# Masking the scores of a two-sequence tile: from a seventh matrix product to a table added by VectorE

## The chip, the cores and the metric

The kernel runs on one core of a Trainium2 chip. The metric is the device time of one execution in microseconds; the median of three runs is given. Engines go by the names of the profile: PE is TensorE (PEld its weight loads), DVE is VectorE, ACT is ScalarE, POOL is GpSimd, SP is SyncE, which here issues DMAs.

## The reference

The layer is a gated cross-attention followed by a gated mixture-of-experts network, in fp32. There are 32 sequences of 64 tokens and width 256. Cut to what matters here:

```python
x   = x + tanh(g_xattn) * xattn(layernorm(x), k_cache=ctx, v_cache=ctx)
x   = x + tanh(g_ffn)   * moe(layernorm(x))      # 8 experts, top 2, plus a shared expert

# xattn, per sequence of 64 tokens (d = 256):
k      = concat([ctx, x @ wk.T])                  # 64 cached and 64 new keys
v      = concat([ctx, x @ wv.T])
scores = (x @ wq.T) @ k.T / sqrt(d)               # 64 x 128
out    = softmax(scores) @ v @ wo.T
```

Each token looks only at the 128 keys of its own sequence. The mask input is all false and is not used.

## The kernel before

The 2048 tokens are worked in four chunks c of 512, a chunk in four tiles j of 128 tokens. A tile therefore holds two sequences of 64. Every fp32 product runs as three products of halves (`hi`·`hi`, `lo`·`hi`, `hi`·`lo`): ScalarE copies a result from its PSUM bank into the `hi` half (L848) and VectorE subtracts that from the bank to get the `lo` half (L1119, L1157). All of these products go through one helper, `chain`, so they carry line L441.

For a tile, TensorE makes a 128x256 block of scores: 128 queries against the 128 new and the 128 cached keys of both sequences. The block lies in bank 4 or 5 (`B[4 + j % 2]`). Half of it belongs to the other sequence and must not count. The kernel before takes care of this on TensorE: the chain of six products has a seventh, `SIDES` x `OTHERS`, called the far product here. `SIDES` is 1 where two tokens are on the same side of the tile; `OTHERS` holds `FAR` = -1e28 at the keys of the other sequence. Both lie in the expert weights' tensor (`ew_hi`), which is free until later, and VectorE writes them with memsets at the start (L1346 to L1352).

Then `row_max` on VectorE (L1165) takes the negated maximum of the row into `nmx`, `exps` on ScalarE (L906) writes exp(score + `nmx`) and its row sum, TensorE transposes the probabilities (`probs_t`, L528), ScalarE and VectorE split them (`probs_hi`, `probs_lo`), and `attend` multiplies them with the values. `residual` on VectorE (L1186) divides by the row sum and adds x into `XB`.

The order of work on each engine is written out by hand, and the chunks overlap: while chunk c is attended, chunk c + 1 is projected (`project`, `project_hi`, `project_lo`; all four projections of a chunk after the first share bank 3, so each waits for `project_lo` of the one before), chunk c − 1 goes through the second LayerNorm and the router, and chunk c − 2 gets its slots at the experts (`two_best`, `counts`, `slots` on VectorE; `scatter` on POOL waits for `slots`). In a chunk TensorE does, in this order: scores of tiles 0 and 1, values 0, transposed probabilities 0, projection 0, scores 2, attention 0, values 1, transposed probabilities 1, projection 1, scores 3, attention 1, and then tiles 2 and 3 without further scores. Chunk 0 begins otherwise: scores 0 and 1, values 0, the transposed first LayerNorm of chunk 1, transposed probabilities 0, scores 2, transposed probabilities 1, values 1, attention 0, projection 0 of chunk 1, scores 3, attention 1, projection 1.

The SP queue loads the shared expert's weights in pieces, a piece when ScalarE and POOL have split the one before (`sw_hi`, `sw_lo`, L344 and L345). In its third step (c = 2) it loads the last 1 MB in two transfers (L350) and behind these stores `XB` of chunk 2 to HBM (L358). `residual` of the next chunk waits for that store before it overwrites `XB` (`d_x2`). After the attention come the shared expert and then 39 expert tiles.

Of the kernel before, what the change touches and what calls it, by code (L numbers as in the profile page):

```python
# [20 lines left out]
P = 128  # L21
N_TOK, D = 2048, 256
KD = D // P
# [21 lines left out]
FAR = -1e28  # L45
# [47 lines left out]
F32 = mybir.dt.float32  # L93
# [3 lines left out]
ALU = mybir.AluOpType  # L97
ACT = mybir.ActivationFunctionType
AX_X = mybir.AxisListType.X
# [5 lines left out]
THREE = ((0, 0), (0, 1), (1, 0))  # L105


def ring(base, j, depth=2):

    return base + max(0, j - depth + 1)  # L110


def build(nc, x, ctx_t, wa, sw, ew, rw, gates, consts, rconsts, out):
    with ExitStack() as stack:
        def sb(name, shape, dt):
            return stack.enter_context(nc.sbuf_tensor(name, shape, dt))

        def sem(name):
# [9 lines left out]
        EW = [sb(f"ew_{s}", [P, EW_W], F32R) for s in ("hi", "lo")]  # L128
# [11 lines left out]
        VO = [e[:, 6656:8704].rearrange("p (j x n) -> p j x n", j=TPC, x=2) for e in EW]  # L140
        PT = [e[:, 8704:9216].rearrange("p (r x n) -> p r x n", r=2, x=2) for e in EW]

        SIDES = EW[0][:, 9216:9216 + P]
        OTHERS = EW[0][:, 9216 + P:9216 + 3 * P]

        EFC = [e[:, 0:EFC_W] for e in EW]
        EPJ = [e[:, EFC_W:EFC_W + EPJ_W] for e in EW]
# [57 lines left out]
        nmx = sb("neg_max", [P, 2], F32)  # L205
        den = sb("softmax_sum", [P, TPC], F32)
# [13 lines left out]
        B = [stack.enter_context(nc.psum_tensor(f"bank{i}", [P, 512], F32)) for i in range(8)]  # L220
# [15 lines left out]
        p_pre, a_z, v_far, v_far0 = map(sem, ("p_pre", "a_z", "v_far", "v_far_zero"))  # L236
# [7 lines left out]
        a_xt, a_ct, a_qk, a_v, a_exp, a_pt, a_x2t, a_lg = map(  # L244
            sem, ("a_xt", "a_ct", "a_qk", "a_v", "a_exp", "a_pt", "a_x2t", "a_lg"))
        v_st1, v_mv1, v_xn, v_xt, v_qk, v_v, v_mx, v_pt = map(
            sem, ("v_st1", "v_mv1", "v_xn", "v_xt", "v_qk", "v_v", "v_mx", "v_pt"))
        v_rd, v_x2, v_st2, v_mv2, v_x2t, v_lg = map(
            sem, ("v_rd", "v_x2", "v_st2", "v_mv2", "v_x2t", "v_lg"))
        g_var1, g_rs1, g_var2, g_rs2, g_ct = map(sem, ("g_var1", "g_rs1", "g_var2", "g_rs2", "g_ct"))  # L250
# [48 lines left out]
        def at_least(eng, semaphore, n):  # L299

            if n > 0:
                eng.wait_ge(semaphore, n)
# [131 lines left out]
        def _(pe):  # L434
            def chain(dst, pairs, waits=()):

                for n, (a, b) in enumerate(pairs):
                    for at, semaphore, count in waits:
                        if at == n:
                            at_least(pe, semaphore, count)  # L440
                    last = nc.tensor.matmul(dst, a, b, start=(n == 0), stop=(n == len(pairs) - 1))  # L441
                return last
# [40 lines left out]
            def scores(c, j):  # L483

                q, keys = QT[c % 2], KC[c % 2]
                waits = [(0, a_exp, ring(4 * c, j))]
                if j == 0:
                    waits += [(0, v_qk, 4 * c + 4), (0, g_ct, c + 1), (0, v_far, 1)]
                    if c > 2:
                        waits += [(0, v_pos, c - 2)]  # L490
                last = chain(B[4 + j % 2][:, 0:2 * P],
                             [(q[a][:, m, j * P:(j + 1) * P], keys[b][:, m, j, :, :].rearrange("p x n -> p (x n)"))
                              for m in range(KD) for a, b in THREE] + [(SIDES, OTHERS)], waits)
                last.then_inc(p_sc, 1)

            def values(c, j):
# [120 lines left out]
            for m in range(KD):  # L617
                last = chain(B[1][:, m * D:(m + 1) * D],
                             [(WA[a][:, 2, k, m * P:(m + 1) * P], WA[b][:, 3, k, :]) for k in range(KD) for a, b in THREE],
                             [(1, wa_lo, 4)] if m == 0 else ())  # L620
            last.then_inc(p_vo, 1)
            scores(0, 0)
            scores(0, 1)
            pe.wait_ge(v_wvo, 1)
            pe.wait_ge(a_wvo, 1)
            values(0, 0)
            first_norm(1, 0)
            first_norm(1, 1)
            probs_t(0, 0)
            scores(0, 2)  # L630
            probs_t(0, 1)
            values(0, 1)
# [213 lines left out]
        def _(act):  # L846
# [54 lines left out]
            def exps(c, j):  # L901
                act.wait_ge(v_mx, 4 * c + j + 1)
                act.wait_ge(p_pt, ring(4 * c, j))
                if j % 2 == 0:
                    at_least(act, v_rd, 4 * c - 2 + j)
                nc.scalar.activation(PR[:, j % 2, :, :, :].rearrange("p x s n -> p (x s n)"), B[4 + j % 2][:, 0:2 * P],  # L906
                                     ACT.Exp, bias=nmx[:, j % 2:j % 2 + 1], accum_out=den[:, j:j + 1]).then_inc(a_exp, 1)

            def probs_hi(c, j):
                act.wait_ge(p_pt, 4 * c + j + 1)  # L910
# [37 lines left out]
            act.dma_start(RWF[:], rw).then_inc(d_rw, 16)  # L948
            first_apply(1)
            exps(0, 0)  # L950
            exps(0, 1)
            v_hi(0, 0)
            probs_hi(0, 0)
            first_hi(1, 0)
            first_hi(1, 1)
            exps(0, 2)
            v_hi(0, 1)
            probs_hi(0, 1)
# [157 lines left out]
        def _(dve):  # L1116
# [45 lines left out]

            def row_max(c, j):
                dve.wait_ge(p_sc, 4 * c + j + 1)
                nc.vector.tensor_reduce(nmx[:, j % 2:j % 2 + 1], B[4 + j % 2][:, 0:2 * P], AX_X, ALU.max, negate=True).then_inc(v_mx, 1)  # L1165

            def v_lo(c, j):
                dve.wait_ge(a_v, 4 * c + j + 1)
# [174 lines left out]
            nc.vector.memset(PADROW[:, D + 1:ROW], 0.0).then_inc(zeroed, 1)  # L1343
            nc.vector.memset(XN[:, :, D:ROW], 0.0)
            nc.vector.memset(SX, 0.0)
            nc.vector.memset(EW[0][:, 9216:9216 + 3 * P].bitcast(F32), 0.0).then_inc(v_far0, 1)  # L1346
            dve.wait_ge(v_far0, 1)
            for b in range(2):
                r = slice(b * SEQ, (b + 1) * SEQ)
                nc.vector.memset(SIDES[r, r].bitcast(F32), 1.0)  # L1350
                far = nc.vector.memset(OTHERS.rearrange("p (x s n) -> p x s n", x=2, s=2)[r, :, 1 - b, :].bitcast(F32), FAR)
            far.then_inc(v_far, 1)  # L1352
            ln1_stats(0, (0, 1))
            ln1_stats(0, (2, 3))
# [18 lines left out]
            def router_low():  # L1373
                dve.wait_ge(rw_hi, 1)
                low = slice(RW_LO, RW_ROWS)
                sub(RW[:, :, low], RWF[:, :, low], RW[:, :, 0:N_E + 1]).then_inc(rw_lo, 1)

            row_max(0, 0)
            row_max(0, 1)
            v_lo(0, 0)  # L1380
            probs_lo(0, 0)
            first_lo(1, 0)
            first_lo(1, 1)
            row_max(0, 2)
            ln1_stats(2)
            v_lo(0, 1)
# [390 lines left out]
```

## Time and profile before

| | |
|---|---|
| time, median of 3 runs | 286.82 us (286.31 to 286.86) |
| profiled execution | 286.08 us |
| its span, first to last instruction | 284.3 us |
| TensorE busy | 271.9 us, 96% of the span, 1788 matmuls |
| VectorE busy | 209.7 us, 74% |
| ScalarE busy | 164.2 us, 58% |
| POOL busy | 134.6 us, 47% |
| mean granted TensorE clock | 0.996 of full speed |

Busy time counts instructions that execute; waiting is not in it. Matmuls are pipelined, so a matmul's own duration (0.28 us) is longer than the distance at which the next can start. In the rows, L numbers are lines of the kernel, `bank` is any PSUM bank, `ew_hi` and `ew_lo` stand for everything kept in the expert weights' tensors during the attention (queries, keys, values, probabilities), and an arrow in square brackets names what ended the idle time before an instruction.

### The profile page before, as it was taken

To read this page: it belongs to the slowest core of one execution; us is meant where nothing else is said; L and a number is where in the kernel's file an instruction comes from. 1 tells how busy PE (TensorE), PEld (TensorE's weight loads), DVE (VectorE), ACT (ScalarE), POOL (GpSimd) and SP (SyncE) were. 2 spreads that over 40 slices of the span, in tenths; PEclk is the share of its full clock that TensorE was granted. 3 is DMA by queue.
4 is the path that set the end of the run, shared out by engine and by line. 5 is a ranking of instruction groups with operands and counts; after the bars stand their busy time and mean duration, and the time that the engine had idled before them with its cause. 6 is when DMAs were issued, how large, how long until landed. Compare 5 with 4: busy or idle time off the path is not lost.

```text
span 284.3 us, 5839 instructions
## 1 busy us (share of the span) xinstructions
PE 271.9 (96%) x1788; PEld 246.7 (87%) x1788; DVE 209.7 (74%) x683; ACT 164.2 (58%) x369; POOL 134.6 (47%) x160
## 2 busy tenths in 40 slices
PE   3999999999999999999999999999999999999994
PEld 3799889889897777898788888899999999998883
DVE  6959767888778779578767858777777878763365
ACT  2875687777455395652245555567676666654330
POOL 2241913714575555663430000087787878776140
PEclk9999999999999999999999999999999999999998
DMA  7452263130046226424335653578887888766796
GB/s 198 186 190 86 75 221 94 59 131 0 23 110 250 78 76 211 154 68 127 127 91 203 221 182 101 161 122 135 139 135 139 134 138 135 119 71 71 265 399 227
DMA packets 25022, 40.18 MB, mean 141 GB/s; under 512 B 2976, under 2 KB 18976, under 8 KB 24992
## 3 DMA queue, kind: packets, MB, share of 16 engines
q1 hardware_dynamic: 16272, 27.43, 30.1%
q0 software_dynamic: 7152, 9.57, 19.9%
q10 hardware_dynamic: 1568, 2.80, 2.7%
q8 instruction: 15, 0.25, 0.4%
q14 instruction: 15, 0.12, 0.1%
HBM read 22.68 MB, written 17.11 MB: 140 GB/s over the span
## 4 chain that ended last, share of the span: by engine, by line
PE 81%; DVE 7%; DMA 5%; ACT 4%; issue 2%; ACTq 0%; DVEq 0%
PE bank L441 62%; PE bank L718 7%; DMA ew_hi<-y_d 3%; PE bank L449 3%; PE bank L817 3%; PE bank L771 3%; DVE work L1482 2%; ACT sh_hi L848 1%; DVE sh_lo L1119 1%; DMA consts_sb<-consts_dram 1%; PE bank L528 1%; ACT ew_hi L848 1%; DVE ew_lo L1119 1%; PE bank L598 1%; ACT work L1028 1%
## 5 line engine op out<-in xcount | busy, mean ns | idle before, releaser
L1685 POOL DMA_INDIRECT y_d<-work,dest_of_slot x39 | 60.5, 1552 | 55.4 <-DMA y_d<-work 38.9
L441 PE MATMUL bank<-ew_hi,xt_hi 128*128 (+2 forms) x172 | 53.9, 323 | 1.1 <-DVE xt_lo L1119 0.7
L441 PE MATMUL bank<-ew_lo,xt_hi 128*128 (+2 forms) x172 | 51.7, 301 | 0.0
L441 PE MATMUL bank<-ew_hi,xt_lo 128*128 (+1 forms) x133 | 40.6, 305 | 0.0
L1645 POOL DMA_INDIRECT xs_d<-xn_all,slot_of_pair x32 | 33.8, 1057 | 10.2 <-issue 7.3
L1119 DVE TENSOR_TENSOR xt_lo<-bank,xt_hi 128x256 fp32r<-128x256 f32 (+2 forms) x90 | 35.6, 397 | 3.6 <-ACT xt_hi L848 2.4
L441 PE MATMUL bank<-xt_hi,sw_hi 128*128 128x512 f32 x88 | 34.8, 395 | 0.2 <-issue 0.2
L848 ACT ACTIVATE xt_hi<-bank 128x256 fp32r<-128x256 f32 (+1 forms) x90 | 32.9, 410 | 2.9 <-PE bank L817 1.1
L441 PE MATMUL bank<-xt_lo,sw_hi 128*128 128x512 f32 x88 | 34.5, 392 | 0.0
L441 PE MATMUL bank<-xt_hi,sw_lo 128*128 128x512 f32 x88 | 34.3, 390 | 0.0
L441 PEld LDWEIGHTS bank<-ew_hi,xt_hi 128*128 128x128 f32 (+1 forms) x172 | 32.4, 189 | 1.8 <-DVE xt_lo L1119 0.9
L441 PE MATMUL bank<-ew_hi 128*128 128x256 f32 (+1 forms) x116 | 33.3, 307 | 0.6 <-ACT ew_hi L848 0.6
L441 PEld LDWEIGHTS bank<-ew_lo,xt_hi 128*128 128x128 f32 (+1 forms) x172 | 32.7, 190 | 0.1
L848 ACT ACTIVATE sh_hi<-work 128x512 fp32r<-128x512 f32 (+1 forms) x24 | 15.2, 632 | 27.9 <-DVE work L1482 20.3
L1119 DVE TENSOR_TENSOR ew_lo<-bank,ew_hi 128x512 fp32r<-128x512 f32 (+1 forms) x41 | 22.8, 582 | 10.9 <-ACT ew_hi L848 9.6
L441 PE MATMUL bank<-ew_lo,ew_hi 128*128 128x256 f32 (+1 forms) x100 | 29.6, 303 | 0.6 <-issue 0.4
L848 ACT ACTIVATE ew_hi<-bank 128x512 fp32r<-128x512 f32 (+1 forms) x45 | 21.9, 518 | 13.8 <-PE bank L441 12.8
L441 PE MATMUL bank<-ew_hi,ew_lo 128*128 128x256 f32 (+1 forms) x100 | 29.9, 305 | 0.0
L718 PE MATMUL bank<-sw_hi,sh_hi 128*128 128x256 f32 x96 | 27.1, 288 | 0.4 <-DVE work L1497 0.3
L718 PE MATMUL bank<-sw_lo,sh_hi 128*128 128x256 f32 x96 | 26.5, 282 | 0.0
L441 PEld LDWEIGHTS bank<-ew_hi,xt_lo 128*128 128x128 f32 x133 | 25.1, 189 | 0.0
L1519 DVE TENSOR_TENSOR work<-work,bank 128x176 f32<-128x176 f32 x39 | 13.2, 338 | 15.8 <-ACT work L1044 15.8
(163 smaller groups left out, 667.3 us busy)
## 6 DMA issues: line engine op xcount, KB each, us to landing
work<-xs_d SPq DMA_DIRECT2D x39, 136.0 KB
weight_stage<-ew_dram SPq DMA_DIRECT2D x10, 486.5 KB, 3.6
y_d<-work SPq DMA_DIRECT2D x6, 512.0 KB
work<-ctx_t_dram SPq DMA_DIRECT2D x4, 512.0 KB, 3.2
ew_hi<-y_d ACTq DMA_DIRECT2D x4, 512.0 KB, 7.1
ew_hi<-y_d SPq DMA_DIRECT2D x4, 512.0 KB, 7.9
xn_all<-x_dram SPq DMA_DIRECT2D x3, 512.0 KB, 6.0
xs_d<-pad_row SPq DMA_DIRECT2D x9, 136.0 KB, 2.4
```

The costliest lines, as they stand in the source:

```text
L441: last = nc.tensor.matmul(dst, a, b, start=(n == 0), stop=(n == len(pairs) - 1))
L449: last = nc.tensor.transpose(bank[:, o:o + P], src[:, k * P:(k + 1) * P], ident)
L528: last = nc.tensor.transpose(B[j % 2][:, x * P:(x + 1) * P], PR[:, j % 2, x, :, :].rearrange("p s n -> p (s n)"), ident)
L718: last = nc.tensor.matmul(B[4 + t][:, 0:D], h[:, t * P:(t + 1) * P], w, start=(j == 0 and n == 0), stop=(j == S_FULL and n == len(parts) - 1))
L771: last = nc.tensor.transpose(rows_bank(n)[:, k * P:(k + 1) * P], EX[:, w, k * P:(k + 1) * P], ident)
L817: last = nc.tensor.transpose(B[4 + v][:, i * P:(i + 1) * P], EH[:, v, i * P:(i + 1) * P], ident)
L848: return nc.scalar.activation(dst, src, ACT.Copy, scale=scale)
L1119: return nc.vector.tensor_tensor(dst, src, hi.bitcast(F32), ALU.subtract)
L1482: nc.vector.tensor_tensor(SHF[0:rows, j % 2, :], STH[0:rows, j % 2, :], h2, ALU.mult).then_inc(v_h, 1)
L1519: nc.vector.tensor_tensor(EH[:, u % 2, 0:F_E], ETH[:, u % 2, :], B[2 + u % 2][:, F_E:2 * F_E], ALU.mult)
L1645: nc.gpsimd.indirect_dma_start(out=xs_d, out_offset=bass.IndirectOffsetOnAxis(ap=POS[:, i, n:n + 1], axis=0), in_=XN[:, n, :], in_offset=N ...
L1685: nc.gpsimd.indirect_dma_start(out=y2_d, out_offset=bass.IndirectOffsetOnAxis(ap=IX[:, n:n + 1], axis=0), in_=EY[:, n % 4, :], in_offset=None,
```

## The change

The far product and `SIDES` are dropped. `OTHERS` stays as a table of 128x256 in fp32 in SBUF. `row_max` becomes one VectorE instruction: it adds the table to the scores, multiplies by -1, writes the result back into the scores' bank, and gives the least of the row, starting from 1e28, into `nmx`. The least of the negated scores is the negated maximum, as before. The Exp reads the negated scores, and so has a scale of -1. The wait for the table moves from TensorE to VectorE.

```diff
-        SIDES = EW[0][:, 9216:9216 + P]
-        OTHERS = EW[0][:, 9216 + P:9216 + 3 * P]
+        OTHERS = EW[0][:, 9216:9216 + 2 * P].bitcast(F32)
...
                 if j == 0:
-                    waits += [(0, v_qk, 4 * c + 4), (0, g_ct, c + 1), (0, v_far, 1)]
+                    waits += [(0, v_qk, 4 * c + 4), (0, g_ct, c + 1)]
...
-                              for m in range(KD) for a, b in THREE] + [(SIDES, OTHERS)], waits)
+                              for m in range(KD) for a, b in THREE], waits)
...
                 nc.scalar.activation(PR[:, j % 2, :, :, :].rearrange("p x s n -> p (x s n)"), B[4 + j % 2][:, 0:2 * P],
-                                     ACT.Exp, bias=nmx[:, j % 2:j % 2 + 1], accum_out=den[:, j:j + 1]).then_inc(a_exp, 1)
+                                     ACT.Exp, bias=nmx[:, j % 2:j % 2 + 1], scale=-1.0, accum_out=den[:, j:j + 1]).then_inc(a_exp, 1)
...
             def row_max(c, j):
                 dve.wait_ge(p_sc, 4 * c + j + 1)
-                nc.vector.tensor_reduce(nmx[:, j % 2:j % 2 + 1], B[4 + j % 2][:, 0:2 * P], AX_X, ALU.max, negate=True).then_inc(v_mx, 1)
+                if c == 0 and j == 0:
+                    dve.wait_ge(v_far, 1)
+                scored = B[4 + j % 2][:, 0:2 * P]
+                nc.vector.tensor_tensor_reduce(out=scored, in0=scored, in1=OTHERS, scale=-1.0, scalar=-FAR, op0=ALU.add, op1=ALU.min,
+                                               accum_out=nmx[:, j % 2:j % 2 + 1]).then_inc(v_mx, 1)
...
-            nc.vector.memset(EW[0][:, 9216:9216 + 3 * P].bitcast(F32), 0.0).then_inc(v_far0, 1)
+            nc.vector.memset(OTHERS, 0.0).then_inc(v_far0, 1)
...
-                nc.vector.memset(SIDES[r, r].bitcast(F32), 1.0)
-                far = nc.vector.memset(OTHERS.rearrange("p (x s n) -> p x s n", x=2, s=2)[r, :, 1 - b, :].bitcast(F32), FAR)
+                far = nc.vector.memset(OTHERS.rearrange("p (x s n) -> p x s n", x=2, s=2)[r, :, 1 - b, :], FAR)
```

## Rows read from the trace of the kernel before

**Rows 1.** The page, chain that ended last, shares of the span by line.

```profile
PE bank L441 62%; PE bank L718 7%; DMA ew_hi<-y_d 3%; PE bank L449 3%; PE bank L817 3%; PE bank L771 3%; DVE work L1482 2%; ACT sh_hi L848 1%; DVE sh_lo L1119 1%; DMA consts_sb<-consts_dram 1%; PE bank L528 1%; ACT ew_hi L848 1%; DVE ew_lo L1119 1%; PE bank L598 1%; ACT work L1028 1%
```

**Rows 2.** Busy time by engine: from:to, length, then PE, PEld, DVE, ACT, POOL.

```profile
16.00:98.00 82.00, 80.48 (x572) 72.50 (x572) 64.31 (x202) 53.98 (x124) 38.35 (x75) 1.00 0.33 112
```

**Rows 3.** Timeline of PE, a score chain and the first matmul behind it.

```profile
82.37 0.28 PE L441 MATMUL bank<-sw_hi,sh_hi 128*128 128x256 f32 x1
...
83.20 0.29 PE L441 MATMUL bank<-ew_hi,xt_hi 128*128 128x256 f32 x1
```

**Rows 4.** Timeline of DVE at the start: start, length, [idle before <- releaser].

```profile
1.50 0.38 DVE L1346 MEMSET ew_hi<- 128x384 f32 x1
...
3.56 0.75 DVE L1130 BATCH_NORM_STATS2 ln_stats<-xn_all 128x6 f32<-128x256 f32 x2 [1.05 <-DMA xn_all<-x_dram]
```

**Rows 5.** Groups by line and shape, 15 to 125 us: count, busy us, mean ns.

```profile
L1119 DVE TENSOR_TENSOR ew_lo<-bank,ew_hi 128x512 fp32r<-128x512 f32 x23 | 15.8, 689 | 10.5 <-ACT ew_hi L848 9.3 <-issue 1.0
...
L1186 DVE SCALAR_TENSOR_TENSOR work<-bank,softmax_scale,xn_all 128x256 f32<-128x256 f32 x16 | 7.7, 480 | 2.1 <-PE bank L441 1.1 <-DVE softmax_scale L1180 0.7
...
L1119 DVE TENSOR_TENSOR ew_lo<-bank,ew_hi 128x256 fp32r<-128x256 f32 x16 | 6.6, 414 | 0.1
L1165 DVE TENSOR_REDUCE neg_max<-bank 128x1 f32<-128x256 f32 x16 | 6.5, 412 | 0.3 <-PE bank L441 0.3
```

**Rows 6.** Timeline of ACT: two Exps with row sums, back to back.

```profile
83.89 0.47 ACT L906 ACTIVATE work<-bank,neg_max 128x256 f32<-128x256 f32 x1 [2.27 <-DVE neg_max L1165]
84.26 0.19 ACT L906 ACTIVATION_READ_ACCUMULATOR work<-bank,neg_max 128x1 f32 x1
84.35 0.47 ACT L906 ACTIVATE work<-bank,neg_max 128x256 f32<-128x256 f32 x1
```

**Rows 7.** Timelines of ACT, DVE and PE in chunk 0, around two projections.

```profile
21.16 0.38 ACT L848 ACTIVATE ew_hi<-bank 128x256 fp32r<-128x256 f32 x1 [0.38 <-PE bank L528]
...
26.34 0.69 DVE L1157 SCALAR_TENSOR_TENSOR sh_lo<-bank,sh_hi 128x512 fp32r<-128x512 f32 x1
...
27.08 0.49 PE L441 MATMUL bank<-xt_hi,ew_hi 128*128 128x512 f32 x1
...
29.52 0.69 DVE L1157 SCALAR_TENSOR_TENSOR sh_lo<-bank,sh_hi 128x512 fp32r<-128x512 f32 x1
...
30.27 0.51 PE L441 MATMUL bank<-xt_hi,ew_hi 128*128 128x512 f32 x1
```

**Rows 8.** Timelines of ACT and PE, first tile of chunk 1.

```profile
40.34 0.19 ACT L906 ACTIVATION_READ_ACCUMULATOR work<-bank,neg_max 128x1 f32 x1
...
40.86 0.38 PE L528 MATMUL bank<-consts_sb,work 128*128 128x128 f32 x2
```

**Rows 9.** Timelines of DVE, ACT and PE, the second half of chunk 1.

```profile
48.74 0.69 DVE L1157 SCALAR_TENSOR_TENSOR ew_lo<-bank,ew_hi 128x512 fp32r<-128x512 f32 x1 [0.43 <-ACT ew_hi L848]
...
54.28 0.23 ACT L934 ACTIVATE work<-work 128x32 f32<-128x32 f32 x1 [0.67 <-DVE work L1235]
...
57.76 0.38 PE L441 MATMUL bank<-ew_hi 128*128 128x256 f32 x1
```

**Rows 10.** Timeline of DVE in chunk 2, the ends of a run without a gap.

```profile
57.47 1.78 DVE L1119 TENSOR_TENSOR ew_lo<-bank,ew_hi 128x512 fp32r<-128x512 f32 x3 [0.70 <-ACT ew_hi L848]
...
68.89 0.69 DVE L1119 TENSOR_TENSOR ew_lo<-bank,ew_hi 128x512 fp32r<-128x512 f32 x1 [0.23 <-ACT ew_hi L848]
```

**Rows 11.** Timelines of DVE, POOL, SP and PE from routing to chunk 3.

```profile
74.38 0.21 DVE L1282 COPY work<-work 128x8 f32<-128x8 f32 x1
...
80.20 2.28 POOL L1670 TENSOR_TENSOR sw_lo<-weight_stage,sw_hi 128x192 fp32r<-128x192 f32 x4
...
83.41 0.42 SPq L358 DMA_DIRECT2D y_d<-work  x1
...
89.56 0.48 DVE L1186 SCALAR_TENSOR_TENSOR work<-bank,softmax_scale,xn_all 128x256 f32<-128x256 f32 x1 [0.69 <-DVE softmax_scale L1180]
...
91.54 0.39 PE L441 MATMUL bank<-ew_hi,ew_lo 128*128 128x256 f32 x1
```

## Prediction

> **What bounds the kernel now.** I read the chain of work that ended last first: the TensorE entries of its lines add up to four fifths of the span, and one of them, the product helper L441, is 62% [rows 1]. Busy time by stretch then says where the changed stage stands [rows 2]: all sixteen score tiles lie between 16 and 98 us. TensorE is busy for 80.5 of these 82 us, VectorE for 64.3, 78%. So in the mean TensorE is the bound, and a product taken from its queue should come off the time. A mean is not enough, though: VectorE is so full that some matmuls already start the moment a VectorE instruction ends, and the change puts work on VectorE. So I went through the engines' timelines for every place where TensorE waits for VectorE or ScalarE in this stretch, and for how much room there is where it does not.
>
> **What is removed.** The far product: a seventh matmul in each of 16 score chains. From the first matmul of one chain to the first behind it is 83.20 − 82.37 = 0.83 us for seven [rows 3], so one is 0.118 us and sixteen are 1.89 us. This is TensorE time in the queue, not yet time of the kernel. Besides, the setup loses a third of one memset of 0.38 us and two smaller ones. VectorE then waits 1.05 us for x anyway [rows 4], so that is worth nothing; without this cover it would be under 0.4 us at the start. TensorE's wait for the table moves to VectorE's own queue, where the table was written long before: nothing. The Exp only gets a scale, in the same instruction: nothing.
>
> **What is added, on VectorE.** A reduction of 0.412 us becomes one instruction that reads the bank and a table in SBUF, writes 256 columns back to the bank, and gives a minimum. No row of before shows this instruction, nor VectorE writing to a bank. The nearest rows [rows 5]: a subtraction of a bank and an SBUF tensor of this shape takes 0.414 us, and the three-operand form with a per-partition scalar 0.480 us. So streaming a second operand costs 0 to 0.07 us more than the reduction. For the minimum to get out, the nearest row is ScalarE's Exp with its sum: a separate accumulator read starts 0.37 us after the Exp, takes 0.19 us, and the next Exp starts 0.46 us after the first [rows 6]. The read thus adds 0.09 us, to the queue and to the result alike. My value is 0 + 0.09 = 0.09 us per tile, called d. Lower bound 0 (it is one pass over the data, as before; the loop of 256 columns is that of the reduction it replaces). Upper bound: a second pass over the data, 0.41 us, as if it ran as a two-operand instruction and a reduction in turn. I take the low value because the two forms with two operands lie close together.
>
> The Trainium skill ("VectorE: DVE Perf Modes", section "Two Vector instructions with no wait between them") says that a VectorE operation that also writes out its accumulator is two instructions, the main one and an accumulator read. No VectorE row of before shows that; if it holds, the sum stays as it is, and if it does not, d falls to 0 and the gain below becomes 0.9 us.
>
> **What of it reaches the end.** I follow the gain of TensorE from point to point where it must wait for another engine; between two such points each removed product counts 0.118, and at such a point only what the waited-for engine gained.
>
> Chunk 0. The tile's probabilities are split by ScalarE right behind TensorE's transpose [rows 7], so up to there the two products already gone count: 0.236. From there VectorE's queue runs on without a gap to the split of the next chunk's first projection, and the next projection on TensorE starts 0.05 us after that split ends: 26.34 + 0.69 = 27.03 against 27.08 [rows 7]. The two products removed in between buy nothing there, and the slower instruction of tile 2 costs d. The same again one projection later, 30.21 against 30.27, with tile 3 in between: another d. Chunk 0 keeps 0.236 − 2d = 0.06 us.
>
> Chunk 1. The first transpose of probabilities (L528) starts at 40.86; the accumulator read that ends the Exp is done at 40.34 + 0.19 = 40.53 [rows 8]. With 0.05 us for the signal, as in [rows 7], 0.28 us of room. TensorE would come 0.236 earlier and the Exp d later, so these two products keep min(0.236, 0.28 − d) = 0.19. The third keeps 0.118. The fourth is lost: from the split of the second projection at 48.74 VectorE runs without a gap to the routing's subtraction, ScalarE waits 0.67 us for that and is then busy through the LayerNorm to the split for the last tile, and TensorE's attention product starts with it at 57.76 and halts within [rows 9]. The slower instruction of tile 3 stands in that run: −d. Sum 0.19 + 0.118 − 0.09 = 0.22 us.
>
> Chunk 2. VectorE runs without a gap from 57.47 to 68.66, where it waits 0.23 us [rows 10]; the three slower instructions in the run (0.27) take up that gap and little more, while the products behind it have over half a microsecond of room. Three products count: 0.354. The fourth is judged with chunk 3.
>
> Chunk 3. Here a transfer decides. The last instruction of chunk 0's routing ends at 74.59 on VectorE; POOL scatters four tiles on it and then splits a piece of the shared weights until 82.48; only then does the SP queue load the last 1 MB of these weights, and behind them the store of chunk 2's sums (issued at 83.41). The first residual of chunk 3 overwrites those sums and starts at 89.56, after 0.69 us for which the row names a reciprocal long done; its attention product was over too, so it is the store [rows 11]. Behind that residual stand VectorE's splits for the second tile, and TensorE halts for them until 91.54. So what TensorE gains between about 70 and 91 us (the fourth product of chunk 2 and all four of chunk 3, 5 x 0.118 = 0.59 us) goes into that wait. VectorE's three further d in chunk 3 go into its own 0.69 us. But the routing instruction that starts the chain stands behind tile 3 of chunk 2: −d. After 91.5 us no score tile is left in front of TensorE, and whatever was gained is passed on.
>
> Sum: 0.06 + 0.22 + 0.354 − 0.09 = 0.54 us of the 1.89. In terms of d it is about 1.0 − 5d. Against the profiled execution, 284.3 us of span and 286.08 us in all, that is 285.5 us. The median of the runs shown is 286.82, 0.74 above the profiled one; there the forecast is 286.3 us. A measurement of this kernel can tell about 0.2% (0.57 us) from no change, so the forecast lies on that line.
>
> **Rivals.** First, TensorE alone is the bound: the halts are short, VectorE's late points find other room (signals, gaps that I count as full), and the store lands earlier because less is in its way. For it: [rows 1, 2]; against it the starts within 0.06 us [rows 7]. Up to 1.89 us less: 284.9; a part of it, 1.0 or more, is likelier than all.
>
> Second, slower: the new instruction streams at half the rate, since it reads and writes the same bank and gives a minimum as well. 256 columns cost what the difference of the 512- and 256-column subtractions says, 0.689 − 0.414 = 0.275 us [rows 5], so d = 0.09 + 0.275 = 0.37. It decides from d = 0.2 (1.0 − 5d = 0), and from d = 0.31 the kernel is measurably slower; at 0.37 the sum is −0.85 us, 287.7. The long run of chunk 2 would then be 1.1 us longer with 0.23 us of gap, which takes its 0.354 us away and some 0.3 us more: 288.3. For it: nothing in the trace writes a bank from VectorE. Against it: reading two operands costs no rate in any row. The Trainium skill ("Vector Engine (DVE) Microarchitecture Reference", section "Points that are easy to get wrong") speaks of halved throughput where a three-operand accumulating form takes two SBUF sources in fp32, for want of a port for the accumulator. Here one source is in PSUM, so by its words it should not bite; no row of before shows an accumulating VectorE instruction, and by the rule it would be this rival.
>
> Third, no change that can be measured, d between 0.1 and 0.2: what TensorE gives up, VectorE's queue takes back at the tight points; 286.3 to 286.9.
>
> **How the numbers follow.** The ledger with d from 0.04 to 0.16 (gain 0.2 to 0.8, 286.0 to 286.6): 0.50. TensorE as the only bound (gain 1.0 to 1.9): 0.20. A d around 0.2, with no gain: 0.15. Half rate or worse: 0.15. Faster by over 0.2% takes the first rival and two fifths of the ledger: 0.40; slower takes the second rival: 0.15; the rest is 0.45. The time is the ledger's, 286.3. The range goes from 285.1 (most of the first rival) to 287.3 (the first half of the second), and leaves out under 2 in 10.
>
> **What would show it.** After: 16 matmuls fewer in L441 and score chains of six; one VectorE group in place of L1165's reduction, near 0.41 to 0.48 us, perhaps with a short read behind it. TensorE's idle time in 16 to 98 us, 1.5 us now, grows by 1.89 − 0.54 = 1.35 us, at the second projection, at the transpose of chunk 1, at the last attention product of chunk 1 and in 84 to 92 us. The first residual of chunk 3 still waits for the store. The forecast is wrong if the new instruction lasts over 0.6 us, if the halts do not grow, or if the store no longer holds chunk 3.

## The result, and the profile after

The changed kernel takes 285.11 us (median of 8 runs, 284.51 to 286.29) against 286.91 us in the same comparison: ratio 0.994, 95% interval 0.9922 to 0.9958, a gain of 1.7 us (1.2 to 2.2). The profiled execution shown here took 284.64 us, with a span of 282.8 us. The forecast was 0.54 us of gain with a range down to 285.1, so the time lies 1.2 us under the forecast and only 0.01 us inside the range, where the first rival put it. That the range held it is luck.

The page of the kernel after, busy time by engine and the chain that ended last by line (answers to [rows 1]):

```profile
PE 269.4 (95%) x1772; PEld 244.4 (86%) x1772; DVE 209.5 (74%) x697; ACT 163.9 (58%) x369; POOL 134.2 (47%) x160
...
PE bank L440 55%; PE bank L717 7%; PE bank L816 3%; PE bank L770 3%; PE bank L448 2%; DVE work L1484 2%; ACT ew_hi L847 2%; ACT sh_hi L847 2%; DMA y_d<-work 2%; DVE ew_lo L1118 2%; POOL xs_d L1647 1%; DMA weight_stage<-ew_dram 1%; DVE sh_lo L1118 1%; DMA consts_sb<-consts_dram 1%; DVE work L1499 1%
```

Sixteen matmuls fewer (1772), as the prediction said. The product helper, now L440, has 55% of the chain where it had 62%. The store of chunk 2's sums (`y_d<-work`) and POOL's scatters (L1647) are on the chain now, and the transfer `ew_hi<-y_d`, which had 3% of it before, is not. Busy time in the stretch of [rows 2]:

```profile
16.00:98.00 82.00, 79.86 (x568) 71.81 (x566) 65.17 (x220) 53.67 (x124) 39.25 (x76) 1.00 0.34 114
```

TensorE's idle time there went from 1.52 to 2.14 us, by 0.62 where 1.35 was forecast: most of the removed products came through. The new instruction, groups by shape (answers to [rows 5]):

```profile
L1167 DVE CUSTOM_DVE_ANT_0 bank<-bank,ew_hi 128x256 f32<-128x256 f32 x16 | 6.7, 424 | 0.0
L1167 DVE DVE_READ_ACCUMULATOR2_ANT neg_max<- 128x1 f32 x16 | 2.3, 142 | 0.0
```

It is an instruction of 424 ns (the reduction took 412 ns) and a read of the minimum of 142 ns. What the read costs is seen in the timelines. VectorE before, then VectorE after:

```profile
25.33 0.99 DVE L1119 TENSOR_TENSOR ew_lo<-bank,ew_hi 128x512 fp32r<-128x512 f32 x2
...
39.52 0.41 DVE L1165 TENSOR_REDUCE neg_max<-bank 128x1 f32<-128x256 f32 x1
39.85 0.68 DVE L1119 TENSOR_TENSOR ew_lo<-bank,ew_hi 128x512 fp32r<-128x512 f32 x1
...
52.23 0.38 DVE L1134 BATCH_NORM_AGGREGATE ln_mean_var<-ln_stats 128x2 f32<-128x6 f32 x4
52.64 1.02 DVE L1119 TENSOR_TENSOR ew_lo<-bank,ew_hi 128x512 fp32r<-128x512 f32 x2
...
277.82 0.69 DVE L1469 TENSOR_TENSOR xn_all<-ew_hi 128x512 f32<-128x512 f32 x1 [0.60 <-DMA ew_hi<-y_d]
```

```profile
24.94 0.99 DVE L1118 TENSOR_TENSOR ew_lo<-bank,ew_hi 128x512 fp32r<-128x512 f32 x2
25.86 0.69 DVE L1156 SCALAR_TENSOR_TENSOR sh_lo<-bank,sh_hi 128x512 fp32r<-128x512 f32 x1
...
38.46 0.69 DVE L1118 TENSOR_TENSOR ew_lo<-bank,ew_hi 128x512 fp32r<-128x512 f32 x1 [0.55 <-ACT ew_hi L847]
39.07 0.42 DVE L1167 CUSTOM_DVE_ANT_0 bank<-bank,ew_hi 128x256 f32<-128x256 f32 x1
39.41 0.14 DVE L1167 DVE_READ_ACCUMULATOR2_ANT neg_max<- 128x1 f32 x1
39.41 0.69 DVE L1118 TENSOR_TENSOR ew_lo<-bank,ew_hi 128x512 fp32r<-128x512 f32 x1
...
51.53 0.38 DVE L1133 BATCH_NORM_AGGREGATE ln_mean_var<-ln_stats 128x2 f32<-128x6 f32 x4
51.82 1.01 DVE L1118 TENSOR_TENSOR ew_lo<-bank,ew_hi 128x512 fp32r<-128x512 f32 x2
...
88.62 0.48 DVE L1189 SCALAR_TENSOR_TENSOR work<-bank,softmax_scale,xn_all 128x256 f32<-128x256 f32 x1 [1.00 <-DVE softmax_scale L1183]
...
276.27 0.69 DVE L1471 TENSOR_TENSOR xn_all<-ew_hi 128x512 f32<-128x512 f32 x1
```

From the reduction to the next instruction were 39.85 − 39.52 = 0.33 us; from the new instruction to the next are 39.41 − 39.07 = 0.34. The read starts together with the next instruction and takes nothing from the queue. ScalarE before and after:

```profile
25.70 0.60 ACT L848 ACTIVATE sh_hi<-bank 128x512 fp32r<-128x512 f32 x1 [0.66 <-PE bank L441]
...
39.96 0.47 ACT L906 ACTIVATE work<-bank,neg_max 128x256 f32<-128x256 f32 x1 [0.56 <-DVE neg_max L1165]
...
52.01 0.87 ACT L848 ACTIVATE ew_hi<-bank 128x512 fp32r<-128x512 f32 x2 [0.84 <-PE bank L441]
```

```profile
25.23 0.60 ACT L847 ACTIVATE sh_hi<-bank 128x512 fp32r<-128x512 f32 x1 [0.51 <-PE bank L440]
...
39.58 0.48 ACT L905 ACTIVATE work<-bank,neg_max 128x256 f32<-128x256 f32 x1 [0.67 <-DVE neg_max L1167]
39.95 0.19 ACT L905 ACTIVATION_READ_ACCUMULATOR work<-bank,neg_max 128x1 f32 x1
...
51.18 0.87 ACT L847 ACTIVATE ew_hi<-bank 128x512 fp32r<-128x512 f32 x2 [0.83 <-PE bank L440]
...
89.93 0.60 ACT L847 ACTIVATE xt_hi<-bank 128x512 fp32r<-128x512 f32 x1 [1.01 <-PE bank L448]
```

The Exp starts 0.51 us after the new instruction (39.07 to 39.58) and started 0.44 us after the reduction (39.52 to 39.96): the result comes 0.07 us later. So d, the price of the new instruction per tile, is 0.01 us in the queue and 0.07 us for whoever waits for the maximum, not 0.09 us for both. TensorE after, and the same places before:

```profile
16.55 0.39 PE L440 MATMUL bank<-ew_hi 128*128 128x256 f32 x1
...
26.61 0.50 PE L440 MATMUL bank<-xt_hi,ew_hi 128*128 128x512 f32 x1
...
40.20 0.44 PE L527 MATMUL bank<-consts_sb,work 128*128 128x128 f32 x2
...
88.06 0.60 PE L448 MATMUL bank<-consts_sb,xn_all 128*128 128x128 f32 x4
...
90.21 0.39 PE L440 MATMUL bank<-ew_lo,ew_hi 128*128 128x256 f32 x1 [0.73 <-DVE ew_lo L1118]
...
97.86 0.38 PE L527 MATMUL bank<-consts_sb,work 128*128 128x128 f32 x2
...
277.73 0.39 PE L717 MATMUL bank<-sw_hi,sh_lo 128*128 128x256 f32 x1
```

```profile
16.70 0.39 PE L441 MATMUL bank<-ew_hi 128*128 128x256 f32 x1
...
99.24 0.38 PE L528 MATMUL bank<-consts_sb,work 128*128 128x128 f32 x2
...
279.17 0.39 PE L718 MATMUL bank<-sw_hi,sh_lo 128*128 128x256 f32 x1 [0.38 <-DVE sh_lo L1119]
```

The next projection starts 0.06 us behind VectorE's split, as in [rows 7] (25.86 + 0.69 = 26.55 against 26.61). The transpose of chunk 1 starts right behind the end of the Exp's read (39.95 + 0.19 = 40.14 against 40.20): the room of [rows 8] is used up. In the stretch of [rows 11] TensorE waits 0.73 us for VectorE's split of the second tile (90.21), which stands behind a residual that waited 1.00 us (88.62; 0.69 before): the store still holds it. From the first score matmul to the last transpose of probabilities (I call this the stage) it was 99.24 − 16.70 = 82.54 us and is 97.86 − 16.55 = 81.31 us, 1.23 us less. At the end of the kernel VectorE's sum at 277.82 had waited 0.60 us for a transfer and TensorE 0.38 us behind it (279.17); at 276.27 and 277.73 neither waits.

### The profile page after: what moved, and what is told of

Read it like the earlier page. It is cut to its first block, busy times and chain, and to the rows that moved or that the text cites. A ratio compares the mean times of both kernels' runs of the same rounds, so it can differ in the third digit from the quotient of the medians.

```text
span 282.8 us, 5820 instructions
## 1 busy us (share of the span) xinstructions
PE 269.4 (95%) x1772; PEld 244.4 (86%) x1772; DVE 209.5 (74%) x697; ACT 163.9 (58%) x369; POOL 134.2 (47%) x160
## 4 chain that ended last, share of the span: by engine, by line
PE 72%; DVE 10%; ACT 5%; DMA 4%; issue 4%; POOL 2%; SPq 0%; ACTq 0%; DVEq 0%
PE bank L440 55%; PE bank L717 7%; PE bank L816 3%; PE bank L770 3%; PE bank L448 2%; DVE work L1484 2%; ACT ew_hi L847 2%; ACT sh_hi L847 2%; DMA y_d<-work 2%; DVE ew_lo L1118 2%; POOL xs_d L1647 1%; DMA weight_stage<-ew_dram 1%; DVE sh_lo L1118 1%; DMA consts_sb<-consts_dram 1%; DVE work L1499 1%
## 5 line engine op out<-in xcount | busy, mean ns | idle before, releaser
L440 PE MATMUL bank<-ew_hi,xt_hi 128*128 (+2 forms) x172 | 54.0, 323 | 1.5 <-DVE xt_lo L1118 0.8
L440 PE MATMUL bank<-ew_lo,xt_hi 128*128 (+2 forms) x172 | 51.7, 300 | 0.0
L440 PE MATMUL bank<-ew_hi,xt_lo 128*128 (+1 forms) x133 | 40.6, 305 | 0.0
L1647 POOL DMA_INDIRECT xs_d<-xn_all,slot_of_pair x32 | 33.4, 1044 | 10.2 <-issue 7.3
L440 PE MATMUL bank<-xt_hi,sw_hi 128*128 128x512 f32 x88 | 34.8, 395 | 0.2 <-issue 0.2
L440 PE MATMUL bank<-xt_lo,sw_hi 128*128 128x512 f32 x88 | 34.5, 392 | 0.0
L440 PE MATMUL bank<-xt_hi,sw_lo 128*128 128x512 f32 x88 | 34.3, 390 | 0.0
L440 PEld LDWEIGHTS bank<-ew_hi,xt_hi 128*128 128x128 f32 (+1 forms) x172 | 32.4, 189 | 2.1 <-DVE xt_lo L1118 1.0
L440 PEld LDWEIGHTS bank<-ew_lo,xt_hi 128*128 128x128 f32 (+1 forms) x172 | 32.7, 190 | 0.1
L440 PE MATMUL bank<-ew_hi 128*128 128x256 f32 (+1 forms) x100 | 30.4, 310 | 0.7 <-ACT ew_hi L847 0.7
L440 PE MATMUL bank<-ew_lo,ew_hi 128*128 128x256 f32 (+1 forms) x100 | 29.6, 302 | 1.4 <-DVE ew_lo L1118 0.7
L440 PE MATMUL bank<-ew_hi,ew_lo 128*128 128x256 f32 (+1 forms) x100 | 29.9, 305 | 0.0
L440 PEld LDWEIGHTS bank<-ew_hi,xt_lo 128*128 128x128 f32 x133 | 25.1, 188 | 0.0
```

The source lines that it names most:

```text
L1647: nc.gpsimd.indirect_dma_start(out=xs_d, out_offset=bass.IndirectOffsetOnAxis(ap=POS[:, i, n:n + 1], axis=0), in_=XN[:, n, :], in_offset=N ...
```

## The experiments

The stage is the better measure: the whole time moves with the first transfers (the first score matmul starts between 16.55 and 19.12 us in these traces). The table gives, in us, what was reached from the start of the first score matmul at the start of the last transpose of each chunk (chunk 3 is the whole stage), and the ratio to the kernel before in the same comparison with its interval. "Tail" is from the last transpose of the experts' part to TensorE's end. A kernel's lead is how much earlier than the kernel before it reaches such a point, and the ledger is the prediction's sum over the chunks. There is one trace of each kernel.

```
kernel                      chunk 0  chunk 1  chunk 2  chunk 3    tail   ratio (95%)
before                        17.20    39.42    61.27    82.54   24.91   1
after                         16.91    38.74    60.07    81.31   24.45   0.9940 (0.9922 to 0.9958)
after_again                   16.96    38.80    60.16    81.50   24.45   0.9930 (0.9913 to 0.9946)
both                          17.25    39.48    61.36    82.76   24.69   1.0003 (0.9986 to 1.0019)
no_mask                       16.84    38.61    59.99    81.28   24.45   0.9937 (0.9918 to 0.9956)
back_six                      17.07    38.91    60.29    81.67   25.04   0.9945 (0.9925 to 0.9965)
back_two                      16.93    38.89    60.34    81.65   25.37   0.9966 (0.9943 to 0.9989)
slow_small                    17.22    39.08    60.47    81.82   24.43   0.9939 (0.9910 to 0.9967)
slow_large                    17.59    40.18    62.63    84.27   24.45   1.0049 (1.0026 to 1.0072)
store_first                   16.91    38.73    60.05    81.41   24.46   0.9936 (0.9917 to 0.9954)
store_first_before            17.19    39.41    61.28    82.71   24.87   0.9995 (0.9974 to 1.0016)
shift_act                     16.91    38.74    60.11    81.35   24.45   0.9940 (0.9920 to 0.9960)
store_first_shift             16.93    38.77    60.12    81.40   24.45   0.9936 (0.9918 to 0.9954)
store_first_scatter_later     16.90    38.74    60.12    80.51       -   1.0051 (1.0026 to 1.0075)
```

**Each half of the change alone.** `both` keeps the new instruction and puts the product back; `no_mask` drops the product and keeps the reduction, so that it leaves out the mask; `after_again` is the kernel after a second time.

```diff
+        SIDES = EW[0][:, 9216:9216 + P]
+        FAR_R = EW[0][:, 9216 + P:9216 + 3 * P]
...
-                              for m in range(KD) for a, b in THREE], waits)
+                              for m in range(KD) for a, b in THREE] + ([(SIDES, FAR_R)] if True else []), waits)
```

and, from the kernel before:

```diff
-                              for m in range(KD) for a, b in THREE] + [(SIDES, OTHERS)], waits)
+                              for m in range(KD) for a, b in THREE], waits)
```

> The kernel after, with the far product put back into all sixteen score chains: VectorE's new instruction alone, TensorE as before. The stage is counted from the start of the first score matmul to the start of the last transpose of chunk 3's probabilities: 82.54 us before, 81.31 after. The ledger's d of 0.09 us at five tight points would make it 0.45 us longer than before (83.0 us of stage, some 287.3 in all). My theory after the traces: VectorE's queue loses only 0.01 to 0.02 us per instruction and the maximum comes 0.07 later, so the stage is 82.5 to 82.7 and the time that of before within 0.2 us. If the instruction had itself brought part of the gain, the stage would be clearly under 82.5.

> The kernel before without the far product and with its plain reduction, so that the two sequences that share a tile are no longer kept apart: the mask is left out of the computation, and its time is that of TensorE's gain alone. If the new instruction costs nothing that counts, stage and time are those of the kernel after within 0.1 us (81.2 to 81.3 us of stage, 285.1 in all). By the ledger's d they are 0.45 us under it (80.9, 284.7). If TensorE were the only bound, 1.89 us under before (80.65).

> The kernel after once more, unchanged, beside the two others: how far a second profile of the same kernel moves. The stage should be 81.3 us again; the start (first score matmul at 16.55 us after, at 16.70 before) and the stretch behind the stage should move by 0.1 to 0.5 us, since they differ between the two profiles without an edit there. If they don't move, that part of the gain belongs to the change.

Measured: `both` has a stage of 82.76 us (before 82.54) and a ratio of 1.0003: VectorE's half costs 0.22 us of stage at most, and 0.09 of it arises up to chunk 2. That is under the ledger's 83.0 and just over the 82.5 to 82.7 expected from the traces. `no_mask` has 81.28 us and 0.9937, as the kernel after: the gain is TensorE's. At the end of chunk 2 it is ahead of the kernel after by 0.08 us and of `after_again` by 0.17, which is the new instruction's price at the tight points as far as one trace of each can tell, and chunk 3 takes most of it back. `after_again` moved: the start by 0.25 us and the stage by 0.19, half of it in chunk 3. So single differences under 0.2 us in the column of chunk 3 say nothing.

**Which products are worth something.** `back_six` puts the product back where the ledger called it worthless (tiles 2 and 3 of chunk 0, all of chunk 3), `back_two` in the fourth tiles of chunks 1 and 2. The first added line is that of `back_six`, the second that of `back_two`.

```diff
-                              for m in range(KD) for a, b in THREE], waits)
+                              for m in range(KD) for a, b in THREE] + ([(SIDES, FAR_R)] if (c, j) in ((0, 2), (0, 3)) or c == LAST else []), waits)
...
+                              for m in range(KD) for a, b in THREE] + ([(SIDES, FAR_R)] if (c, j) in ((1, 3), (2, 3)) else []), waits)
```

> The kernel after, with the far product put back in six of sixteen tiles: tiles 2 and 3 of chunk 0 and all four of chunk 3, those that the ledger counted as worth nothing. The ledger, and my reading of the trace: the stage stays at 81.3 us (up to 81.4). TensorE as the only bound: 6 x 0.118 = 0.71 us more, 82.0.

> The kernel after, with the far product put back in two tiles only: the fourth of chunk 1 and the fourth of chunk 2. The ledger counted both as lost (a run of VectorE without a gap, and the store): stage 81.3 us as after. My reading of the two traces is that both came through: 0.24 us more, 81.55; the step from 80.2 to 80.3 us of TensorE's lead at the routing of chunk 0 and at the end of chunk 1 goes back by 0.118 each.

Measured: the six cost 81.67 − 81.31 (or − 81.50) = 0.36 (0.17) us, not 0.71: 0.11 to 0.16 arises in chunk 0, whose two are worth about half of their 0.24. The four of chunk 3 cost 0.04 to 0.14 of their 0.47 (from chunk 2 to chunk 3 21.38 us, against 21.24 and 21.34), which can't be told from nothing: `store_first`, without a product there, has 21.36. The two of `back_two` cost 0.15 to 0.34 us, 0.18 to 0.27 of it by the end of chunk 2: both are worth about their 0.118. The ledger had lost them; the reading of the trace in the expectation holds.

**VectorE made slower.** One line ahead of the new instruction:

```diff
+                nc.vector.memset(SPARE[:, (4 * c + j) * 32:(4 * c + j + 1) * 32], 0.0)
 or
+                nc.vector.tensor_reduce(SPARE[:, 4 * c + j:4 * c + j + 1], OTHERS, AX_X, ALU.max)
```

> The kernel after, with a VectorE memset of 32 columns ahead of each of the sixteen new instructions (0.09 us, about 0.1 in the queue): the ledger's d put in on purpose. Its five tight points say 5 x 0.1 = 0.5 us more, 81.8 us of stage, some 285.6 in all. If VectorE's lateness were absorbed, no change. If all sixteen counted, 1.6 us more.

> The kernel after, with a reduction of the 128x256 table ahead of each of the sixteen new instructions (0.41 us, 0.33 in the queue): the half-rate rival with its d put in on purpose. The ledger's slope of five tight points says 1.65 us more, and with the long run of chunk 2 about 2 (83.0 to 83.3 us of stage, 286.8 to 287.2 in all: as before or slower). If all sixteen counted, 5.3 us more.

VectorE's timelines, small and large dose:

```profile
40.00 0.69 DVE L1119 TENSOR_TENSOR ew_lo<-bank,ew_hi 128x512 fp32r<-128x512 f32 x1 [0.55 <-ACT ew_hi L848]
40.65 0.09 DVE L1168 MEMSET spare<- 128x32 f32 x1
40.65 0.41 DVE L1169 CUSTOM_DVE_ANT_0 bank<-bank,ew_hi 128x256 f32<-128x256 f32 x1
...
40.97 0.69 DVE L1119 TENSOR_TENSOR ew_lo<-bank,ew_hi 128x512 fp32r<-128x512 f32 x1
```

```profile
41.19 0.41 DVE L1168 TENSOR_REDUCE spare<-ew_hi 128x1 f32<-128x256 f32 x1
41.51 0.42 DVE L1169 CUSTOM_DVE_ANT_0 bank<-bank,ew_hi 128x256 f32<-128x256 f32 x1
...
41.85 0.69 DVE L1119 TENSOR_TENSOR ew_lo<-bank,ew_hi 128x512 fp32r<-128x512 f32 x1
```

The small dose failed as a dose: the memset starts with the new instruction, and from one split to the next are 0.97 us (40.00 to 40.97) against 0.95 after. The stage grew by 0.3 to 0.5 us all the same, but 0.22 of it is a single later start in chunk 0, of the LayerNorm statistics that the code lets wait for a transfer of x (0.56 us behind the new instruction instead of 0.34). So the expected 81.8 us was met by luck, and the small dose decides nothing. The large dose is 41.51 − 41.19 = 0.32 us, and the stage grew by 2.8 to 3.0 us, the time to 288.46. That is some 9 tiles' worth, not 5, nor the 1.65 to 2 us of the expectation: a larger delay meets, it seems, more tight points than the five of the ledger. The second rival's time for d = 0.37 (287.7 to 288.3) is near this one, but by two errors that cancel: the gain without a price is 1.8 us (`no_mask`) and not 1.0, and the price of such a delay is about 3 us and not 1.85 to 2.45. Its d wasn't there.

**What holds chunk 3.** The SP queue's store of chunk 2's sums, ahead of the loads instead of behind them; after and before:

```diff
+                if c == LAST - 1:
+                    sp.wait_ge(v_x2, 4 * c + 4)
+                    sp.dma_start(y2_t[1, c], XB).then_inc(d_x2, 16)
                 if c < LAST:
                     sp.wait_ge(sw_hi, c + 1)
...
-                else:
+                elif c < LAST - 1:
                     sp.wait_ge(v_x2, 4 * c + 4)
```

> The kernel after, with the store of chunk 2's sums put ahead of the loads of the last 1 MB of shared weights in the SP queue. If the store is what holds the first residual of chunk 3 (1.00 us of VectorE's wait, 0.88 us of TensorE's halt at 89.2 us), the residual starts right behind the reciprocal, the halt goes, and the stage is up to 0.9 us shorter (80.4 to 81.0). If it is something else, or the loads then come too late for the stage's end, the stage stays at 81.3.

> The kernel before with the same exchange of store and loads. The residual waited 0.69 us here and TensorE halted 0.47 us behind it, then 0.37 us for the Exp: up to 0.6 us less than before (81.9 to 82.5 us of stage). With the store out of the way the products of chunk 3 should be worth more: by the ledger the step from this kernel to the one with both changes is 1.23 plus up to 0.4 us.

`store_first`, timelines of VectorE, ScalarE and TensorE:

```profile
87.88 0.16 DVE L1186 RECIPROCAL softmax_scale<-softmax_sum 128x2 f32<-128x2 f32 x1
88.08 0.48 DVE L1192 SCALAR_TENSOR_TENSOR work<-bank,softmax_scale,xn_all 128x256 f32<-128x256 f32 x1
```

```profile
90.48 0.60 ACT L850 ACTIVATE xt_hi<-bank 128x512 fp32r<-128x512 f32 x1 [0.60 <-PE bank L451]
```

```profile
88.49 0.60 PE L451 MATMUL bank<-consts_sb,xn_all 128*128 128x128 f32 x4
...
91.68 0.38 PE L588 MATMUL bank<-work 128*128 128x32 f32 x2 [0.23 <-ACT work L908]
```

The residual starts right behind the reciprocal, 0.20 us after it, so it was the store that it had waited for (1.00 us in the kernel after, at 88.62). But the stage stays at 81.41 us, and with the same exchange in the kernel before it is 82.71 us, which is no gain either. TensorE now waits for the Exp at 91.68, which stands behind ScalarE's xt_hi at 90.48. That copy needs only the transposes that start at 88.49 (L451) and are over 0.60 us later, and it starts 1.99 us after their start; the row names these transposes, since nothing else is recorded. In twelve traces with the scatters in their old place it is 1.87 to 2.07 us, and in the thirteenth (`slow_large`) 1.67. The store was a wait, and not the limit.

Two tries at ScalarE's standstill: 25 waits in place of one at the start of its program, and the scatters of chunk 0's second choice moved on POOL from 84 us to behind the LayerNorm step of chunk 3.

```diff
-            act.wait_ge(tanh_g, 16)
+            for _ in range(25):
+                act.wait_ge(tanh_g, 16)
...
-                if c == LAST:
-                    scatter(c - 3, 1)
                 rstd2(c, 0)
+                if c == LAST:
+                    scatter(c - 3, 1)
```

> The kernel after, with 25 waits that are long fulfilled put at the start of ScalarE's program, so that each later instruction of ScalarE stands 25 places further on; nothing else changes. In seven traces ScalarE stands still for 1.0 to 1.1 us between the end of the values product of chunk 3's second tile and its xt_hi copy, for no wait that the trace shows, and TensorE waits for the Exp behind it. If the standstill belongs to a place in ScalarE's program (the q14 instruction packets of the trace come every 12 to 20 us), it moves some 8 ScalarE rows ahead, to the Exps of tiles 0 and 1, where ScalarE has over 2 us of idle time: no standstill at 88 to 91 us, a stage of 81.0 to 81.3 us. If it belongs to the transfers that run at that time (store, loads, scatters), it stays where it is.

> Both: the store of chunk 2's sums ahead of the loads, and ScalarE's program moved by 25 places. With the store early alone the residual started at once, but the stage stayed at 81.41 us, since the Exp behind ScalarE's standstill came no earlier. If the two are the two limits of chunk 3, the stage falls by what TensorE then has left of its lead there: 0.3 to 0.9 us, 80.5 to 81.1. If the standstill doesn't move, 81.4 again.

> The kernel with the store ahead of the loads, and with the four scatters that POOL runs from 84 to 89 us (chunk 0's second choice) put behind the LayerNorm step of chunk 3, so from about 94 us. ScalarE's standstill kept its distance to these scatters in nine traces (xt_hi 1.80 to 1.93 us behind the start of the fourth) and did not move with ScalarE's own program. If they cause it, xt_hi comes about 1 us earlier, TensorE's wait for the Exp at 91 us goes, and the stage falls to 80.5 to 81.2 us. If xt_hi still stands 1.9 us behind the transposes, the scatters are not the cause, and the stage is 81.4 again.

Moving ScalarE's program did nothing (81.35 and 81.40; the standstill stays). The trace holds only 12 instructions more than after (5832 against 5820), so the shift may have been smaller than 25. It did move one thing: a packet of the queue q14 (kind "instruction" on the page) falls between 87 and 88 us after, and between 78 and 79 us in `shift_act` and `store_first_shift`. So such a load is not what holds ScalarE here. With the scatters moved the standstill is gone. `store_first_scatter_later`, ScalarE, TensorE, and busy time from 110 to 120 us (the last three figures are granted clock, share of DMA and GB/s):

```profile
91.42 0.61 ACT L850 ACTIVATE xt_hi<-bank 128x512 fp32r<-128x512 f32 x1
```

```profile
90.69 0.60 PE L451 MATMUL bank<-consts_sb,xn_all 128*128 128x128 f32 x4
...
107.92 0.41 PE L588 MATMUL bank<-work 128*128 128x32 f32 x2 [1.54 <-DVE work L1267]
...
110.84 1.11 PE L451 MATMUL bank<-consts_sb,xn_all 128*128 128x128 f32 x4 [1.82 <-ACT xn_all L886]
```

```profile
110.00:120.00 10.00, 9.16 (x31) 7.34 (x32) 6.63 (x15) 4.90 (x10) 4.78 (x5) 0.69 0.47 155
```

The copy starts 0.73 us after the transposes (90.69 to 91.42), and the stage is 80.51 us, 0.8 to 1.0 shorter. The packet of q14 still stands shortly ahead of the copy (between 89 and 90 us). So the standstill goes with the exchange on POOL, which moves the scatters behind POOL's LayerNorm step. That the scatters are the cause is the likeliest reading; by which path they would act the runs don't show, the LayerNorm step moved too, and one trace shows it. The scatters moved alone, with the store in its old place, were not run. The kernel as a whole is slower (288.72 us, ratio 1.0051): the scatters stand now ahead of POOL's next LayerNorm steps, TensorE waits 1.54 and 1.82 us at 108 and 111 us, and the granted clock falls there: it is 1.00 from 104 to 108 us, 0.86 from 108 to 110, 0.50 (1.2 of 2.4 GHz) from 110 to 116 and 1.00 again from 117; the mean of the row is 0.69. The profiled execution took 291.76 us, so only its part up to chunk 3 is compared; its columns of chunks 0 to 2 are those of `store_first` within 0.07 us. No version here beats the kernel after by more than its interval.

## Why the prediction was right in sign and short in size

**What is removed** was right: `no_mask` shows that the gain is the products' alone.

**The price of the new instruction** was the step that failed first: "The read thus adds 0.09 us, to the queue and to the result alike." It was taken from ScalarE's Exp with its sum [rows 6], where the next Exp starts behind the read. VectorE starts its next instruction together with the read: 0.01 us in the queue, 0.07 for the result. Of the five times that d stands in the ledger, four are for the queue (0.08 us too much) and one is for the result (at the transpose of chunk 1, 0.02 too much): some 0.34 us. The Trainium skill ("VectorE: DVE Perf Modes", section "Two Vector instructions with no wait between them") says that an operation that writes out its accumulator is two instructions; the trace agrees (424 and 142 ns). The same section gives a model by which an instruction is held until all earlier ones have finished where an operand starts in another group of 32 partitions than the last one in that memory (and behind one case of a pointer scalar, which this instruction is not). All operands here span 128 partitions, so by it the read and the next instruction are not held, and the trace agrees again (both rows start at 39.41). The prediction used the first half of the rule and not the second.

**Chunks 0 and 1** gave 0.24 to 0.29 and 0.38 to 0.39 us where 0.06 and 0.22 were forecast. Besides d, the ledger called VectorE's queue "without a gap" because no idle time stands in its rows. The distances between starts say otherwise. The split at 26.34 [rows 7] starts 1.01 us behind the pair at 25.33, and after it is 0.92 (24.94 to 25.86); the pair at 52.64 starts 0.41 us behind the aggregation at 52.23, and after it is 0.29. What VectorE waited for is ScalarE: each of these instructions starts 0.63 or 0.64 us behind the start of ScalarE's copy, before (25.70 and 52.01) as after (25.23 and 51.18). Waits of 0.09 and 0.12 us stood there unprinted, and TensorE's lead came through them. `back_two` confirms the fourth product of chunk 1.

**Chunk 2** gave 0.49 to 0.52 us: the three products forecast (0.354) and the fourth (0.118).

**Chunk 3** was right in its sum and wrong in its cause. The stage's lead goes from 1.20 (1.11) us at the end of chunk 2 to 1.23 (1.04): the four products buy nothing, as forecast. But the store, which does hold the residual, isn't why: with it out of the way nothing is gained. The halt behind the store is given back at the next wait, for the Exp behind ScalarE's standstill (behind the product at 91.54 in [rows 11]), as far as the one trace without that standstill can show it. The ledger stopped at the first late point and didn't ask what would end last behind it.

**The kernel's end** has no term in the ledger. The tail is 24.43 to 24.46 us in the eight traces without any far product, and 24.69 to 25.37 in the five with one, where VectorE's sums wait for a transfer (277.82 above). Against before that is 0.46 us, and with 1.04 to 1.23 us of stage it makes 1.5 to 1.7 us, about the measured gain. The stretch between stage and tail, without an edit, takes 156.45 to 156.88 us in these thirteen traces, with and without the products, so one profile against another can be off by 0.4 us. Why these transfers land earlier is open; more products don't make them later (25.37 us with two, 25.04 with six, 24.69 to 24.91 with sixteen).

**The rivals.** The first named the size, and with its "gaps that I count as full" a part of the mechanism. TensorE alone is not the bound: of 1.89 us the stage gave 1.04 to 1.23, and `back_six` shows products that cost little. The second would have come true at its d: 0.32 us more per tile made the kernel slower than before. The Trainium skill ("Vector Engine (DVE) Microarchitecture Reference", section "Points that are easy to get wrong") speaks of halved throughput with two sources in SBUF that are not bf16. With fp32 sources, one of them in PSUM, the trace shows 424 ns against 412, no halving, as the prediction read it.

## What to carry to other kernels

Take an instruction's price in a queue from start to start with what follows it, on the same engine: a duration, or another engine's pattern, can be wrong by the whole effect. A queue without printed gaps may still hold waits of a tenth of a microsecond; compare the distances of starts with those of the same pair elsewhere before a gain is called lost there. And behind a late point, look for the wait that ends last after it: taking the named one away (the store) moved nothing until the unnamed one (ScalarE's standstill) went too.

## What the hardware showed

- VectorE reads a bank and an SBUF table, writes the bank in place and gives a row minimum at the reduction's pace: 0.34 us from start to start against 0.33, for 128x256 in fp32.
- ScalarE's copy in chunk 3 comes 1.87 to 2.07 us behind the start of its transposes in twelve traces in which POOL issues indirect scatters just before (84 to 89 us in the kernel after), and 0.73 us behind it in the one trace with these scatters moved away: 1.1 to 1.3 us of standstill that no recorded wait accounts for.
- Around two TensorE halts of 1.54 and 1.82 us (`store_first_scatter_later`) the granted clock fell from 1.00 to 0.50 for the stretch from 110 to 116 us; from 16 to 98 us in the kernel after it was 1.00, and the longest halt there was 0.73 us.
